# A two-layer transformer kernel: where the down weights are decoded, where four score tiles are made, and how a threshold is chosen

**Trace summary.** The page is one execution under the profiler, slowest core; times in us unless marked ns, Lnnn a source line. Parts: engine busy times, 40 slices in busy tenths (PEclk is TensorE's granted clock), DMA queues, the critical chain, the costliest instruction groups (busy, mean ns, idle before and its releaser), DMA issues.

```text
span 4596.7 us, 76959 instructions
## 1 busy us (share of the span) xinstructions
PE 3623.5 (79%) x20241; PEld 1516.8 (33%) x20241; DVE 2912.7 (63%) x7144; ACT 2123.3 (46%) x4657; POOL 1939.9 (42%) x4116
## 2 busy tenths in 40 slices
PE   6867878888886637777777777777777777899998
PEld 3432222232233312333333333333333333344443
DVE  4656777777733448888888888888788885000001
ACT  0102333333331157777777777777777774000000
POOL 7777887778840034344344434434433431000000
PEclk8876787888797756767767767767767766999999
DMA  2233233232112210000000000000000000300003
GB/s 79 68 74 59 49 61 62 56 62 52 36 47 54 64 44 16 12 19 19 11 20 18 12 20 18 12 19 19 12 19 19 11 12 4 116 9 9 0 0 82
DMA packets 299877, 158.09 MB, mean 34 GB/s; under 512 B 235312, under 2 KB 256816, under 8 KB 299344
## 3 DMA queue, kind: packets, MB, share of 16 engines
q1 hardware_dynamic: 292176, 130.25, 12.9%
q0 software_dynamic: 7168, 22.03, 1.5%
HBM read 105.79 MB, written 45.61 MB: 33 GB/s over the span
## 4 chain that ended last, share of the span: by engine, by line
issue 23%; PE 21%; POOLq 11%; DVE 6%; POOL 5%; DVEq 2%; DMA 1%; ACT 1%; SPq 0%; ACTq 0%
PE banks L1663 8%; POOLq L854 5%; PE banks L1671 4%; PE banks L268 2%; PE banks L1599 2%; DVE top L968 2%; POOL pmove L837 1%; DVEq L955 1%; POOLq L838 1%; DVE y L1057 1%; POOL pgap L847 1%; POOLq L844 1%; POOL pflag L834 1%; POOLq L856 1%; POOLq L846 1%
## 5 line engine op out<-in xcount | busy, mean ns | idle before, releaser
L777 ACT ACTIVATE junk<-S,probe 128x256 bf16<-128x256 f32 (+6 forms) x1568 | 1277.1, 820 | 78.8 <-POOLq L895 58.1
L653 PE MATMUL banks<-K,Q 128*128 128x512 bf16 (+3 forms) x1472 | 585.2, 439 | 384.8 <-DVE S L921 212.9
L786 ACT ACTIVATE PT<-banks 128x512 f32<-128x512 f32 (+1 forms) x640 | 348.4, 545 | 402.5 <-PE banks L704 384.9
L1392 ACT ACTIVATE gPT<-banks 128x1024 f32<-128x1024 f32 x320 | 299.7, 937 | 499.9 <-PE banks L1310 352.9
L900 POOL TENSOR_TENSOR probe<-excess,cnt 128x7 f32<-128x7 f32 x192 | 40.0, 209 | 962.3 <-ACT junk L777 961.4
L960 DVE TENSOR_SCALAR_CACHE_REDUCE y<-S,probe 128x256 bf16<-128x256 f32 (+6 forms) x448 | 393.6, 878 | 47.3 <-issue 0.2
L1278 PE MATMUL banks<-gK,gQ 128*128 128x512 bf16 (+3 forms) x768 | 280.7, 394 | 179.3 <-DVE gmax L1435 130.8
L921 DVE TENSOR_SCALAR_CACHE_REDUCE S<-banks 128x640 f32<-128x640 f32 (+7 forms) x512 | 381.3, 751 | 55.7 <-PE banks L656 53.2
L1663 PE MATMUL banks<-ffn_x,w_gu 128*128 128x512 f32 x896 | 387.5, 595 | 12.1 <-DMA w_gu<-gate_up_weights 12.1
L968 DVE MAX8 top<-banks 128x8 f32<-128x256 f32 (+6 forms) x448 | 371.4, 829 | 29.7 <-issue 19.5
L720 PE MATMUL banks<-PT,V 128*32 128x128 f32 x4608 | 336.2, 339 | 57.4 <-ACT PT L786 35.1
(11 more groups left out here) (222 smaller groups left out, 6431.2 us busy)
## 6 DMA issues: line engine op xcount, KB each, us to landing
gQ<-qkT SPq DMA_DIRECT2D x128, 128.0 KB, 4.2
Q<-qkT SPq DMA_DIRECT2D x256, 64.0 KB, 2.1
qkT<-parts SPq DMA_DIRECT2D x96, 160.0 KB, 2.4
o<-attended SPq DMA_DIRECT2D x32, 256.0 KB, 3.0
K<-qkT SPq DMA_DIRECT2D x256, 32.0 KB, 2.0
gate_up_weights<-dq_res POOLq DMA_DIRECT2D x32, 224.0 KB, 2.3
w_gu<-gate_up_weights SPq DMA_DIRECT2D x14, 512.0 KB, 8.2
xin<-in_x SPq DMA_DIRECT2D x16, 256.0 KB, 2.8
```

Source lines behind the costliest of these rows:

```text
L653: mm = nc.tensor.matmul(ps[:, lo:hi], b["Q", k][:, r, j * P:(j + 1) * P], b["K", k][:, lo:hi], start=True, stop=not (diagonal or lacking i ...
L777: nc.scalar.activation(b["junk", (m + k) % 2][:, 0:width(j)], b["S", k % 2][:, r, x:x + width(j)], ACT.Sign, bias=b["probe", k % 2][:, r, ...
L786: nc.scalar.activation(b["PT", slot(s)][:, :, 0:wide], score_T(s)[:, :, 0:wide], ACT.Exp).then_inc(sem("p_ready_1"), 1)
L1392: nc.scalar.activation(b["PT", slot(s)][:, :, 0:wide], score_banks(s).rearrange("p a (h q) -> p (a h) q", h=2)[:, :, 0:wide], ACT.Exp).the ...
```

**Starting point.**

| | us |
|---|---|
| median of three runs | 4607.17 |
| the profiled execution's own time | 4598.39 |
| its span | 4596.7 |
| TensorE busy (clock granted 0.775 on the mean) | 3623.5 |
| VectorE busy | 2912.7 |
| ScalarE busy | 2123.3 |
| GpSimd busy | 1939.9 |

**Computes.**

```python
x = x + _L0_attn_ref(_layernorm(x), w_qkv, w_o) + _L0_ffn_ref(_layernorm(x), ...)
xn = _layernorm(x)
# layer 1, attention
draft = einsum('bhqd,bhkd->bhqk', qr, kr) + causal_mask
_, kept = top_k(draft, 128)
attn = softmax(draft / sqrt(16), over the kept indices that are not in the future)
out = einsum('bhqk,bhkd->bhqd', attn, v).transpose(0, 2, 1, 3).reshape(B, S, D) @ Wo.T
# layer 1, FFN: q in 0..15, one scale (absmax) for 64 weights
W = NF4_CODE[q].reshape(-1, 64) * absmax[:, None]      # gate, up (1792 x 512), down (512 x 1792)
y = einsum('bsm,hm->bsh', silu(xn @ Wg.T) * (xn @ Wu.T), Wd)
x = x + out + y
```

**Modification.** The down weights are decoded by VectorE in the FFN, eleven steps behind each of the first 28 tiles of h, straight into the tile that TensorE reads; the codes are loaded there from the inputs. The FFN does gate and up for two blocks, then the down product of both. In layer 1's attention the last four of the 16 score tiles of the turn after next are made in the first two slots of the next turn. The choice of the threshold is written with fewer and wider instructions, with row tile 0 among them. The splitting of the maxima into three bf16 parts is placed between the steps of the last bracket, and one normalisation between the counts of round four. In layer 1's projection the 64 small products of the squares come behind the last tile.

```diff
 DOWN_STEPS = 21
+DOWN_RATE = 11
 TARGET = TOP - 3.4
...
-                if l == 1:
-                    pe.wait_ge(sem("squared_1"), CREDIT + i + 1)
-                    pe.wait_ge(sem("norms_kept_1"), CREDIT + i)
-                    for c in range(RB - 1):
-                        mm = nc.tensor.matmul(NORM_PS[:, c * 8:c * 8 + 8], b["sq", k][:, c, :], by_head[:, :], start=True, stop=True)
-                    mm.then_inc(sem("norms_done_1"), 1)
...
             over_tiles(pe, body)
+            if l == 1:
+                pe.wait_ge(sem("squared_1"), NT)
+                for i in range(NT):
+                    for c in range(RB - 1):
+                        mm = nc.tensor.matmul(NORM_PS[:, i // NB, c * 8:c * 8 + 8, i % NB], b["sq"][:, i, c, :], by_head[:, :],
+                                              start=True, stop=True)
+                mm.then_inc(sem("norms_done_1"), 1)
...
         WINDOW_AT = [4 + 9 * q // NTEST for q in range(NTEST)]
-        STORES_AT = {NSTEP - 3: range(0, 4), NSTEP - 2: range(4, 10), NSTEP - 1: range(10, NTILE)}
+        STORES_AT = {NSTEP - 3: range(0, 4), NSTEP - 2: range(4, 8), NSTEP - 1: range(8, 12)}
+        LATE_STORES_AT = {0: range(12, 14), 1: range(14, NTILE)}
         ROWS_AT = [3, 7, 14]
...
                                 below(q, w, k, window_tile(w, not following))
+                    if before and following and i in LATE_STORES_AT:
+                        for n in LATE_STORES_AT[i]:
+                            stored_scores(n, w + 1, (k + 1) % PAIR_BUFFERS, store_tile(w - 1))
                     if before and i in ROWS_AT:
...
-            def split(w, k):
...
             def window(w, k, first, between):
 
+                dve.tensor_copy(b["top"][:, :, 1:NB, WINDOW], b["probe", k % 2][:, :, 0, 1:NB])
                 for n in range(NTEST + 2):
                     v.drain()
...
             def choose(k):
...
+                def rows_of(tile):
+                    return tile[:, :, :].rearrange("p r j -> p (r j)")
+
+                def each(ap, n):
+                    return ap.rearrange("p (a n) -> p a n", n=1).to_broadcast([P, 2 * NB, n])
+                cnt, theta, counted, reached = (rows_of(t) for t in (b["cnt", k], b["theta"], b["counted"], b["reached"]))
+                top = b["top"][:, :, :, :].rearrange("p r j n -> p (r j) n")
+                pick = b["pick"]
+                dve.scalar_tensor_tensor(pick[:, :, :], each(cnt, WINDOW + 1), 1.0 - TOP,
+                                         b["ranks"][:, :].rearrange("p (a n) -> p a n", a=1).to_broadcast([P, 2 * NB, WINDOW + 1]),
+                                         ALU.add, ALU.is_equal)
+                dve.scalar_tensor_tensor(counted, cnt, TOP - WINDOW + 0.5, cnt, ALU.is_ge, ALU.mult)
+                v.drain()
+                dve.tensor_tensor(pick[:, :, :], pick[:, :, :], top, ALU.mult)
+                v.drain()
+                dve.tensor_reduce(theta, pick[:, :, :], AX.X, ALU.add)
+                v.drain()
+                dve.tensor_tensor(pick[:, :, 0:WINDOW], top[:, :, 0:WINDOW], each(theta, WINDOW), ALU.is_ge)
+                v.drain()
+                dve.tensor_reduce(reached, pick[:, :, 0:WINDOW], AX.X, ALU.add)
+                v.drain()
+                dve.tensor_tensor(reached, reached, counted, ALU.add)
+                v.drain()
+                dve.tensor_scalar(reached, reached, float(TOP), None, ALU.not_equal, ALU.max, accum_out=b["open"][:, 0:1])
                 v.drain()
 
                 dve.transpose(b["openT"][:, :], b["open"][:, :])
...
-            def count4(w, k):
+            def count4(w, k, between):
 
                 v.wait_ge(sem("t4_ready_1"), CREDIT + w * 2 + 2)
                 for j in range(1, NB):
                     if j % 3 == 1 and j > 1:
                         v.drain()
+                    if j == 4:
+                        between()
                     dve.tensor_scalar(b["y", j % 3][:, 0:width(j)], b["S", k][:, 1, SCOL[j]:SCOL[j] + width(j)],
                                       b["probe", k][:, 1, 0, j:j + 1], None, ALU.is_ge, ALU.add,
                                       accum_out=b["cnt", k][:, 1, j:j + 1])
                 v.drain()
                 v.wait_ge(sem("signed_1"), CREDIT + (w + 1) * SIGNS)
-                dve.tensor_tensor(b["probe", k][:, 0, 1, 1:NB], b["excess"][:, 0, 1:NB], b["cnt", k][:, 0, 1:NB], ALU.subtract)
-                dve.tensor_scalar(b["probe", k][:, 1, 1, 1:NB], b["cnt", k][:, 1, 1:NB], 2.0, -2.0 * TARGET, ALU.mult, ALU.add)
-                v.drain()
-                bracket(v, dve, b, "v", k, slice(0, 2))
+                v.wait_ge(sem("max_in_psum_1"), CREDIT + 2 * w)
+                ts, tt = dve.tensor_scalar, dve.tensor_tensor
+                top, rest = b["max", k][:, :, :], b["rest"][:, :, :]
+                part = [b["parts"][:, :, :, n].rearrange("p j r -> p r j") for n in range(3)]
+                probe, ends, gap = b["probe", k][:, :, :, 1:NB], b["ends", k][:, :, :, :, 1:NB], b["vgap"][:, :, :, 1:NB]
+                flag, move, value = b["vflag"][:, :, :, 1:NB], b["vmove"][:, :, :, :, 1:NB], b["probe", k][:, :, 1, 1:NB]
+                tt(b["probe", k][:, 0, 1, 1:NB], b["excess"][:, 0, 1:NB], b["cnt", k][:, 0, 1:NB], ALU.subtract)
+                ts(b["probe", k][:, 1, 1, 1:NB], b["cnt", k][:, 1, 1:NB], 2.0, -2.0 * TARGET, ALU.mult, ALU.add)
+                ts(part[0], top, -1.0, None, ALU.mult)
+                v.drain()
+                ts(flag[:, :, 0, :], value, -FROZEN, None, ALU.is_gt)
+                ts(flag[:, :, 1, :], value, FROZEN, None, ALU.is_lt)
+                for end in range(2):
+                    tt(move[:, :, end], probe, ends[:, :, end], ALU.subtract)
+                dve.scalar_tensor_tensor(rest, top, -1.0, part[0], ALU.mult, ALU.subtract)
+                v.drain()
+                for end in range(2):
+                    tt(move[:, :, end], move[:, :, end], flag[:, :, end:end + 1, :].to_broadcast([P, 2, 2, NB - 1]), ALU.mult)
+                dve.tensor_copy(part[1], rest)
+                v.drain()
+                tt(ends, ends, move, ALU.add)
+                tt(part[2], rest, part[1], ALU.subtract)
+                v.drain().then_inc(sem("parts_ready_h"), 1)
+                tt(gap, ends[:, :, 0], ends[:, :, 1], ALU.subtract)
+                v.drain()
+                ts(gap[:, :, 1, :], gap[:, :, 1, :], 1.0, 1.0, ALU.max, ALU.mult)
+                tt(gap[:, :, 0, :], gap[:, :, 0, :], value, ALU.mult)
+                v.drain()
+                dve.reciprocal(gap[:, :, 1, :], gap[:, :, 1, :])
+                v.drain()
+                tt(gap[:, :, 0, :], gap[:, :, 0, :], gap[:, :, 1, :], ALU.mult)
+                v.drain()
+                tt(probe[:, :, 0, :], probe[:, :, 0, :], gap[:, :, 0, :], ALU.subtract)
+                v.drain()
...
             def turn(w, k, before, here, following, ahead):
                 two, b2 = k % 2, (k - 1) % 2
+                long_before = not isinstance(w, int) or w >= 2
                 if here:
-                    count4(w, two)
-                if not isinstance(w, int) or w >= 2:
+                    count4(w, two, lambda: long_before and normalise(3, w - 2, two))
+                elif long_before:
                     normalise(3, w - 2, two)
-                if here:
-                    split(w, k)
...
-            def load_down(c):
...
-            def store_down(c):
...
-                if 1 <= u <= MC:
-                    store_down(u - 1)
-                    if u + 1 < MC:
-                        load_down(u + 1)
...
-                        for n in CHUNKS_AT[s]:
-                            largest(n, u + 1)
-                            if down and n < DOWN_STEPS:
-                                down_step(n, u, k % 2)
...
+            load_x(1, 1)
+            for c in range(MC):
+                if c >= 2:
+                    eng.wait_ge(sem("down_made"), c - 1)
+                eng.dma_start(b["q", c % 2][:, :], down_q[c * P:(c + 1) * P, :]).then_inc(sem(f"down_in{c % 2}"), 16)
+                if c >= 1:
+                    eng.wait_ge(sem("down_made"), c)
+                for h in range(2):
+                    eng.dma_start(b["am"][64 * h:64 * h + 64, :],
+                                  down_am[2 * c + h:2 * c + h + 1, :].to_broadcast([64, D])).then_inc(sem("down_am_in"), 16)
+            for k in range(2):
...
+        def ffn_tensor(pe, b):
+            credit(pe, "f", "gu_done", "down_done")
+            with pe.Fori(0, TB // 2) as t:
+                for k in range(2):
+                    tb = t * 2 + k
+                    pe.wait_ge(sem(f"ffx_in{k}"), t * 16 + 16)
+                    for m in range(MC):
+                        pe.wait_ge(sem(f"w_in{m // 2}"), 16 * 2)
+                        pe.wait_ge(sem("h_ready_f"), CREDIT + tb * MC + (m - 1))
+                        for u in range(2):
+                            for c in range(KC):
```

(115 more changed lines are left out.)

152 lines of the change are left out of this document (28 added, 124 removed).

**After the run.** The edit saved 5.8% of the run time.

The changed kernel took 4333.66 us, the median of four runs (4325.23 to 4345.44), against 4605.13 us before (four runs, one more than the opening section has): a ratio of 0.9415, 95% interval 0.9385 to 0.9444. The profiled execution took 4340.44 us (span 4338.9, 257.8 less than before).

A forecast was written before the change was run, and what follows sets the result against it. The prediction took the kernel to run stage after stage, with VectorE's chain setting the turn in threshold attention. Its terms, -75 - 80 - 8 + 70 = -93 us, gave about 4512 us, range 4420 to 4590.

The forecast's parts named there:

- The sum of -93 us: Whole kernel: -75 layer 0's attention, -80 layer 1's attention, -8 layer 1's projection, +70 FFN; about 4512 us.
- units of 61 us to lose some 5: Layer 0's attention: each of fourteen units gets some 5 us shorter without the down steps, -75 us.
- its sentence on the FFN: FFN: the down steps, moved onto the path, cost 21.1 us a chunk beside a busy GpSimd.
- forecast -80: Layer 1's attention: shorter threshold choice, split maxima and later scores together give -80 us.
- I had 105 and kept a quarter back: Layer 1's attention: choice and splitting save 105 us over 32 turns; ScalarE and the chain through GpSimd keep a quarter.
- the later scores fill TensorE's waits, worth little alone: Layer 1's attention: later score tiles use TensorE's waiting time and bring little by themselves; within the -80 us together.
- forecast +70: FFN: +55 us taken for slots made longer by the down steps, +15 us for the first codes.
- 730 forecast for every step: FFN: each down step perhaps 0.73 us with GpSimd quiet, plus 0.09 behind the drain.
- The first codes: FFN: the first down codes queue behind all gate and up weights, +15 us.
- forecast -8: Layer 1's projection: the norms at its end give -8 us.

**Why the prediction was right or wrong.**

The direction was right; the time, 4512 us with a range of 4420 to 4590, was wrong: the kernel took 4333.66. (The sum of -93 us gives 4514 from the 4607 us that stand ahead of the prediction; the 2 us change nothing.)

**The main cause.** The gain comes from layer 0's attention, 1024.8 to 759.5 us, and there from taking 21 decoding steps of each of 14 units off VectorE. With this move alone in the kernel before, the kernel took 4385 us against 4609 and the phase 758.8 us. The steps kept VectorE busy for 295 us there (its busy time fell by 281 us, 748.8 to 467.9, as the other instructions took some 15 us more), and the phase fell by 266. In the phase VectorE and TensorE hand chunks to each other, so a step between two chunks of maxima held up TensorE's next products: TensorE's wait for the maxima fell from 157.5 to 32.3 us with the move. The maxima themselves did not get faster (664 and 668 ns on the mean). With eleven of the 21 steps left out, the phase took 892.5 us, between the two.

That VectorE's idle time stayed (276 before, 291 after) is in part chance. Of the 276 us, 45 stood directly ahead of the steps: 27.6 of short pauses and 17.7 of one wait, in which the first step had its scales brought by a DMA while TensorE stood still for 16.3 us. So some 16 us of the 266 are this single wait and not the work of the steps; it was still there with half of the steps and gone with the move. VectorE's other waits grew, from 231 to 291 us.

**The step that failed: "units of 61 us to lose some 5".** This term of the sum, -75 us for layer 0's attention, measured -265. I priced the move by TensorE, from a window (1160 to 1320 us) that I called mostly without the steps. It was not: cut finer, 1120 to 1220 us still has VectorE busy 78.8 of 100 us and a clock of 0.77, and only 1220 to 1320 us shows 62.2 of 100, TensorE 91.3 and a clock of 0.92. In the two rows, behind start, end and length, stand the busy times of TensorE, its weight loads, VectorE, ScalarE and GpSimd, the clock, and the DMA engines' share and GB/s:

```profile
1120.00:1220.00 100.00, 89.20 (x603) 30.86 (x601) 78.78 (x124) 36.15 (x45) 81.62 (x96) 0.77 0.22 48
1220.00:1320.00 100.00, 91.27 (x727) 32.92 (x729) 62.21 (x110) 44.69 (x56) 80.20 (x99) 0.92 0.08 23
```

The last of the steps began at 1236.8 us. And the steps' own price, 21.1 us in a unit of some 61 to 64 on the engine for whose maxima TensorE waited, was in the prediction, but only in its sentence on the FFN. 265 us over fourteen units is 19 us each, 18 without the single wait.

Of TensorE's side, 130 us of the 266 are waiting that ended (191.8 to 62.1 us idle) and 136 us are the same 5632 products in less time (833.0 to 696.7). The second fits the ratio of the mean granted clocks, 833.0 x 0.79 / 0.94 = 700; the same estimate gives 765 us with half of the steps, where 747 were measured (some 15 us too few), and 812 with the steps bunched at the unit's end, where 727 were, so it is a rough one. The Trainium skill, in "TensorE: Matmul & The Clock Gate", section "HAM oscillation — how this bites in real kernels", says that waits between bursts of products, there for DMAs, throw the clock back to its lower level again and again; the trace agrees as far as it goes, with a mean of 0.79 between the two levels (1.2 and 2.4 GHz) where TensorE idled for 192 of 1025 us, and 0.94 where it idled for 62 of 759. A higher clock was not enough to shorten the phase: with extra products in its score steps it rose to 0.90 and the phase took 110 us more; with the steps bunched at the unit's end TensorE was busy 106 us less and the phase took 35 us more. So the steps taken away are the cause of the 266 us, and the clock rose with them; how much of the 266 the higher clock adds is not shown, as the phase was not run with the steps in place and nothing but the clock raised.

**Layer 1's attention: forecast -80, measured -4.** The mechanism of the shorter VectorE chain was right. The choice of the threshold went from 5.6 to 3.9 us in a turn, and the stretch from VectorE's last bracket to the next count from 6.6 to 4.2, one normalisation having moved into the counts ahead of it. With the four score tiles put back into their old slots the phase took 2171.7 us, 96 less than before, where I had 105 and kept a quarter back for the other engines. What failed is "the later scores fill TensorE's waits, worth little alone". They cost 91 us: with the tiles back the kernel took 4242.6 us and not 4333.7. VectorE copies those tiles right after the twelve before, and TensorE makes them only behind the first slots of the next turn. I asked whether TensorE had room for the work and not when its reader wants it.

**The FFN: forecast +70, measured +36.** That the steps would make VectorE the slower engine of a slot was right, the size was off twofold. A step that joins two operands with a scalar took 693 ns without GpSimd (730 forecast for every step) and a scaling 427 ns, so a slot takes some 8.3 us and not 9.7, while TensorE needs 7.1. The first codes did make VectorE wait 8.8 us, of 15 forecast, but TensorE's idle time in gate and up rose by 32.9 us in all.

**Layer 1's projection: forecast -8, measured -23.** The small products of the norms within each tile had made TensorE wait for ScalarE's squares (28.5 us, sixteen times); gathering them is worth 35.5 us (250.7 us for the phase with the move alone, 215.2 with both). The move of the down weights takes 12.6 of it back (238.1 to 250.7), because GpSimd's decoding now reaches into this phase.

**What to carry to other kernels.**

Work that stands between the tiles which one engine hands to another can be worth much of its own duration, though both engines show idle time. Here the first 171 us of it gave 132 and the last 110 gave some 116. Compare that engine's busy time with the phase, and set the sum "busy time removed, idle time kept" beside a sum that starts from the other engine's waits; how well it holds depends on what the idle time is made of. Look also for a single long wait that leaves with the work. Work moved to a later place in an in-order queue has to be set against the moment at which its reader wants it, not against room in the queue. A lever read from a stretch "without" the work holds only if a finer cut shows that the work is really gone from it.

**What the runs showed of the hardware.**

- An instruction of VectorE that reads two tiles of 128 x 512 fp32 in SBUF took 1005 to 1212 ns on the mean of its group beside a busy GpSimd (in layer 0's attention) and 693 ns in the FFN, where GpSimd does nothing; a scaling took 469 to 1030 ns beside it and 427 without. The 21 steps cost 21.1 us a chunk in layer 0 and 13.2 in the FFN. The Trainium skill, in "SBUF — State Buffer", section "SBUF: two separate sides", describes an exclusive lock on the ports that VectorE and GpSimd share, taken by VectorE's instructions with two SBUF inputs or in its two-port modes, or by GpSimd's; these durations agree with it, though no trace shows the lock itself. GpSimd slowed too: its own instructions on two tiles of 128 x 448 took 1160 to 1187 ns in the two largest groups with VectorE's steps beside them and 1134 to 1136 ns after the change.
- The mean granted clock of a phase is not the clock of its work: with the steps bunched it was 0.81, 0.02 above that of before, yet TensorE was busy with the same products for 727 us and not 833, some 15 us of which may be missing records. TensorE's waits were few and long and not many and short; that this is the reason is not shown.
- In layer 1's attention of the changed kernel TensorE stood still six times, 21.2 us together and 4.0 at most, ahead of its products with the values, with nothing in the profile that it waited for; before it was 18.4 us in six times, and with the score tiles back in their old slots 32.5 us in twelve. In four turns of the kernel before, VectorE waited at most 1.5 us for a score tile; with the late tiles behind such a stop of 3.68 us it waited 5.93.
